# Dummy products from the first instruction, another order of the first transfers, two product steps behind the first expert group, and router values in PSUM

## The chip, the cores and the metric

The program runs on the 8 cores of one Trainium2 chip. Each core has TensorE (PE, matrix products; PEld is its weight load), VectorE (DVE), ScalarE (ACT), GpSimd (POOL) and SyncE (SP), which here only issues DMA transfers. On-chip memory is SBUF (128 partitions) and PSUM (8 banks of 2 KB per partition, where PE writes). The metric is the device time in microseconds (us) of the slowest of the 8 cores. Nothing is exchanged between cores: each computes 128 of the 256 tokens of one of 4 batches, and reads all weights itself.

## What is computed

Four layers, each an attention-like part and a feed-forward part, with a layernorm ahead of each and the input added after it. The change touches the first two parts.

```
x = x + L0_xattn(layernorm(x), ctx_512, W_k, b_k, gamma, beta)
x = x + L0_ffn(layernorm(x), router_weight, w_gate, w_up, w_down, ws_*, w_shared_gate)
x = x + L1_xattn(...);  x = x + L1_ffn(...)      # 16 heads; ternary weights
x = x + L2_xattn(...);  x = x + L2_ffn(...)      # thresholded neighbours; 8 small experts
x = x + L3_xattn(...);  x = x + L3_ffn(...)      # 16 heads; 16 experts and a shared one

L0_xattn: kv = ctx @ W_k.T + b_k;  out = p @ kv;  sim = out @ kv.T / 16
          attn = softmax((sim - mean) * rsqrt(var) * gamma + beta)
L0_ffn:   probs = softmax(x @ router_weight.T); the 4 largest of 16 are kept
          h = silu(x @ w_gate) * (x @ w_up) * score;  out = h @ w_down + sigmoid(.) * shared
L2_xattn: sim = Q K.T of ctx; of 256 values in a row the 76 largest are kept
```

## The kernel before

It is written engine by engine, each with its own instruction list in program order, and semaphores between them. One core's weights are 41.5 MB, streamed by SP in one hand-written order of transfers. SP stops at a transfer whose buffer is not free yet, and everything after it stops too.

**The start.** `l0_attention` is a chain of small products with PE, DVE and ACT taking turns. When it is done, X gets the first result, DVE writes the centred input (L811), PE transposes it (L420), DVE copies it to XT (L814), and PE forms the router logits (L513).

**The first feed-forward part, `ffn(0)`.** All 17 experts together are 28 blocks of 128 hidden columns, in NG = 7 groups g of 4. The weights of a group are a gate/up transfer of 1,024 KB into `ringGU` (4 slots) and a down transfer of 512 KB into `ringD` (4 slots). Group 0 is multiplied in float32 (L526). For groups 1 to 6 ("split") ACT rounds gate and up weights to float32r (`high`, two casts, L1156), DVE and POOL compute what is left (L909, L1368, L1359), and PE multiplies three times (L548). For g, PE's order is: split products of g, a product step if there is one, transposes of the hidden values of g-1 (L558), down products of g-2 (L566). ACT's order in pass g is: silu of g (L1214), copy of a product step (L1134 or L1139), the two casts for g+2, then the copy of the transposed values of g-1 (L1231). So when the weights of g+2 are late, ACT stands at their cast, the copy behind it is late, and with it PE's transposes of the next pass.

**Product steps (`fuse`).** The second attention multiplies its weights with each other ahead of need. Steps 0 to 7 of layer 0 take group by group (two steps each) from `rawB`, which the transfers "B" of 896 KB fill. Even steps are L444, odd ones L455. Before, steps 0 and 1 (FUSE_FIRST) stand at the end of `l0_attention`, steps 2 to 5 behind groups 2 to 5 (FUSE_FFN), steps 6 and 7 in `attention(0)`.

**The rounds (`neighbours`).** Between groups DVE finds the 76 largest of `SIM`, in 10 rounds of MAX8 and MATCH_REPLACE8 on `twork`, a copy of SIM made in round 0 (L893).

**The router.** ACT writes the exponentials to `pr` (L1192, L1193); DVE picks the largest and writes `pk` and `score` (L863 to L877). Both `pr` and `pk` are in SBUF. It is used in `ffn(0)` and in `ffn(1)`, the last part.

**Keeping PE busy.** `keep_clock(count, bank)` issues count/2 products of 128x256 whose result nobody reads.

## Time and profile before

| | |
|---|---|
| time, median of 3 runs | 231.49 us (230.23 to 231.65) |
| profiled execution, its own time | 230.95 us |
| its span, slowest core (core 1) | 229.1 us |
| spans of the eight cores | 224.7 to 229.1 us |
| PE, DVE, ACT, POOL busy (share of the span) | 198.6 (87%), 133.3 (58%), 119.1 (52%), 54.8 (24%) us |
| read from HBM | 41.53 MB, 182 GB/s over the span |
| chain that ended last | PE 52%, DVE 14%, DMA 11%, ACT 9%, issue 8% |

The time of an execution is that of the slowest core's span and some 1.85 us around it. A float32 product stands as two records. In a timeline row the first number is the start in us from the span's start, the second the length; in brackets stands how long the engine had been idle, and what ended that. A row of busy times by window gives the window, its length, the busy time of PE, PEld, DVE, ACT and POOL with their instruction counts, PE's granted clock as a share of 2.4 GHz, the busy share of the DMA engines, and their GB/s.

### The profile page before, as it was taken

What the parts mean: (1) busy time and instruction counts of PE and PEld (TensorE: products, weight loads), DVE (VectorE), ACT (ScalarE), POOL (GpSimd) and SP (SyncE); (2) the same over time, 40 slices, a digit from 0 to 9 for tenths busy, and PEclk for the clock granted to TensorE, in tenths of its full rate; (3) what the DMA queues carried; (4) which work ended last, traced back from release to release, by engine and by line L of the source; (5) the groups of instructions that cost most, each with busy time, mean ns of one, the idle gap of its engine ahead of it and who ended that gap; (6) DMA issues with size and microseconds to landing.
All of it is one profiled execution on the core that took longest, in us unless ns stands there. A gap on an engine that the chain in (4) does not pass through costs nothing.

```text
span 229.1 us, 4496 instructions; the slowest of 8 cores (224.7 to 229.1 us)
## 1 busy us (share of the span) xinstructions
PE 198.6 (87%) x1293; PEld 143.0 (62%) x1293; DVE 133.3 (58%) x383; ACT 119.1 (52%) x271; POOL 54.8 (24%) x42
## 2 busy tenths in 40 slices
PE   0987979999999989999886856988879789899995
PEld 0654447787878768777554635736646447488884
DVE  2351799878442548798557846311756536967720
ACT  2144649674243746854566536435896516546220
POOL 1001478585000000000001001009080001937400
PEclk9999999999999999999999979659999999999999
DMA  5999999999999999995850450000505000072300
GB/s 96 294 305 334 336 318 364 334 343 329 341 336 327 338 325 332 267 225 119 240 184 4 142 226 3 0 0 0 183 6 184 3 0 0 0 277 93 92 0 23
DMA packets 8615, 41.94 MB, mean 183 GB/s; under 512 B 1104, under 2 KB 1936, under 8 KB 6416
## 3 DMA queue, kind: packets, MB, share of 16 engines
q1 hardware_dynamic: 8592, 41.66, 56.6%
q8 instruction: 11, 0.18, 0.3%
q14 instruction: 12, 0.10, 0.1%
HBM read 41.53 MB, written 0.13 MB: 182 GB/s over the span
## 4 chain that ended last, share of the span: by engine, by line
PE 52%; DVE 14%; DMA 11%; ACT 9%; issue 8%; SPq 4%; DVEq 1%; POOL 1%; ACTq 0%; POOLq 0%
PE banks L566 11%; DMA ringGU<-in_w 11%; PE banks L548 10%; PE banks L604 3%; ACT WORK L1277 3%; PE banks L558 3%; PE banks L647 3%; PE banks L677 2%; PE banks L669 2%; PE banks L455 2%; PE banks L659 2%; DVE WORK L982 2%; PE banks L616 2%; PE banks L427 2%; PE banks L635 2%
## 5 line engine op out<-in xcount | busy, mean ns | idle before, releaser
L548 PE MATMUL banks<-WGr,XTr 128*128 128x512 f32 x144 | 37.9, 411 | 1.2 <-POOL WGr L1359 1.1
L548 PEld LDWEIGHTS banks<-WGr,XTr 128*128 128x128 f32 x144 | 26.8, 188 | 8.4 <-issue 2.6
L1359 POOL TENSOR_TENSOR WGr<-ringGU,WGr 128x1024 fp32r<-128x1024 f32 x12 | 29.4, 2448 | 3.4 <-ACT WGr L1156 3.4
L1156 ACT CAST WGr<-ringGU 128x1024 fp32r<-128x1024 f32 x24 | 24.6, 1048 | 9.5 <-PE banks L548 5.0
L566 PE MATMUL banks<-ringD,WORK 128*128 128x256 f32 x112 | 26.2, 379 | 0.0
L1377 POOL TENSOR_TENSOR rstd<-vare,minus_half 128x1 f32<-128x1 f32 x9 | 5.2, 583 | 80.8 <-ACT twork L1125 53.4
L566 PEld LDWEIGHTS banks<-ringD,WORK 128*128 128x128 f32 x112 | 20.3, 190 | 2.3
L1368 POOL TENSOR_TENSOR WGr<-ringGU,WGr 128x512 fp32r<-128x512 f32 x12 | 17.3, 1444 | 14.9 <-ACT WGr L1156 10.2
L982 DVE TENSOR_REDUCE WORK<-banks 128x2 f32<-128x512 f32 x16 | 11.1, 692 | 14.6 <-PE banks L647 13.1
L1277 ACT ACTIVATE WORK<-banks,WORK,rstd 128x256 f32<-128x256 f32 x32 | 17.9, 562 | 1.5
L923 DVE SCALAR_TENSOR_TENSOR WORK<-banks,score,WORK 128x176 f32<-128x176 f32 (+12 forms) x46 | 14.5, 373 | 5.3 <-PE banks L548 3.7
L990 DVE TENSOR_SCALAR WORK<-WORK 128x256 f32<-128x256 f32 x32 | 12.8, 400 | 3.4
L909 DVE TENSOR_TENSOR WGr<-ringGU,WGr 128x512 fp32r<-128x512 f32 x10 | 13.3, 1330 | 2.3 <-ACT WGr L1156 2.3
L647 PE MATMUL banks<-keys,queries 64*128 64x256 f32 x64 | 11.2, 425 | 3.7 <-ACT queries L1265 3.7
L1377 POOL TENSOR_TENSOR small<-vare,plus_half 128x1 f32<-128x1 f32 x1 | 0.5, 547 | 53.3 <-DVE vare L799 53.3
L659 PE MATMUL banks<-ident,WORK 128*128 128x128 f32 x64 | 10.1, 280 | 3.0 <-ACT WORK L1285 2.3
L1231 ACT COPY WORK<-banks 128x512 f32<-128x512 f32 x14 | 8.2, 584 | 8.4 <-PE banks L558 8.3
L1274 ACT ACTIVATE WORK<-WORK,rstd 128x2 f32<-128x2 f32 x16 | 4.8, 299 | 13.6 <-DVE WORK L982 10.1
L677 PE MATMUL banks<-PF,WORK 128*128 128x256 f32 x32 | 11.1, 429 | 0.1
L455 PE MATMUL banks<-rawB 128*64 128x256 f32 x64 | 10.0, 437 | 1.0 <-ACT rotated L1134 1.0
L1285 ACT COPY WORK<-banks 128x512 f32<-128x512 f32 x16 | 9.4, 587 | 2.4 <-PE banks L659 2.3
L659 PEld LDWEIGHTS banks<-ident,WORK 128*128 128x128 f32 x64 | 7.0, 141 | 5.8 <-issue 5.7
(231 smaller groups left out, 366.4 us busy)
## 6 DMA issues: line engine op xcount, KB each, us to landing
ringGU<-in_w SPq DMA_DIRECT2D x14, 1024.0 KB, 9.0
ringD<-in_w SPq DMA_DIRECT2D x14, 512.0 KB, 13.3
rawB<-in_B SPq DMA_DIRECT2D x4, 960.0 KB, 23.6
rawB<-in_B SPq DMA_DIRECT2D x4, 896.0 KB, 12.4
rawA<-in_A SPq DMA_DIRECT2D x4, 896.0 KB, 12.8
ringGU<-in_w1ffn SPq DMA_DIRECT2D x3, 1024.0 KB, 16.0
rawA<-in_Wq SPq DMA_DIRECT2D x4, 512.0 KB, 11.3
rawA<-in_Kq SPq DMA_DIRECT2D x4, 384.0 KB, 13.0
```

The costliest lines, as they stand in the source:

```text
L455: last = mm(bank[(q % 2) * C:(q % 2 + 1) * C, (q // 2) * D:(q // 2 + 1) * D], rKv[:, g, q, :], rWo[:, g, q, :], start=True, stop=True)
L548: last = mm(bank[:, :], XTr[:, x, k, :], WGr[:, m % 2, y, w, k * GW:(k + 1) * GW], start=(k == 0 and x + y == 0), stop=(k == KD - 1 and x ...
L566: last = mm(PB[6][:, 0:D], HT[:, n % 2, q * P:(q + 1) * P], ringD[:, ring_slot(f, g), q * D:(q + 1) * D], start=(g == 0 and q == 0), stop= ...
L647: last = mm(score_banks(l, t)[:, e, :], Q2[own, n % 2, :], keys[own, :], start=True, stop=True)
L659: last = tr(PB[7][:, (k * 2 + e) * P:(k * 2 + e + 1) * P], expw(l, t)[:, e, k * P:(k + 1) * P], ident[:, :])
L677: mm(PB[6][:, 0:D], CCT[:, n % 2, :], PF[:, t, :], start=(t == 0), stop=(t == PAIRS - 1)).then_inc(sem("y_done"), 1)
L923: last = v.scalar_tensor_tensor(hid[:, n % 2, lo:hi], PB[2 + n % 2][:, lo:hi], score[:, e:e + 1], sil[:, n % 2, lo:hi], ALU.mult, ALU.mult)
L982: v.tensor_reduce(nmx[:, n % 2, :], score_banks(l, t), AX.X, ALU.max, negate=True)\
L1156: sc.copy(WGr[:, m % 2, 0, w, :], ringGU[:, ring_slot(f, g), w * KD * GW:(w + 1) * KD * GW]).then_inc(sem(("gate_high", "up_high")[w]), 1)
L1277: sc.activation(expw(l, t)[:, e, :], score_banks(l, t)[:, e, :], ACT.Exp, bias=nmr[:, n % 2, e:e + 1], scale=rstd[:, 0:1], accum_out=esum[ ...
L1359: g_.tensor_tensor(WGr[:, m % 2, 1, 1, :], ringGU[:, ring_slot(f, g), o:2 * o], WGr[:, m % 2, 0, 1, :].bitcast(F32), ALU.subtract)\
L1368: g_.tensor_tensor(WGr[:, m % 2, 1, 0, GW:2 * GW], ringGU[:, ring_slot(f, g), GW:2 * GW], WGr[:, m % 2, 0, 0, GW:2 * GW].bitcast(F32), ALU ...
```

## The change

1. A filled tile AX_ is set first on DVE, and PE multiplies it with itself (`keep_clock` with a new argument `source`, results to bank 7): 6 products ahead of the first transposes, 1 at each of three places in `l0_attention`, 5 at its end, 1 behind the transposes of `ffn(0)`.
2. The transfers before `ffn(0)` and in it are put in another order; none is added or dropped, and the buffers' waits are the same.
3. Steps 0 and 1 leave `l0_attention`; steps 0 to 5 stand behind groups 1 to 6. ACT's first cast for group 1 moves from the end of `l0_attention` behind its copy XTr.
4. `odds` and `chosen`, two unused pieces of PSUM bank 6, take the place of `pr` and `pk` in both routers (`pr` stays for the small experts).
5. Round 0 of `neighbours` reads SIM itself; the copy to `twork` is gone.

```diff
+WARM_START = (12, 2, 2, 2, 10, 2)
-        pk = sb("pk", [P, E])
+        odds, chosen = banks[:, 6, 320:320 + EX], banks[:, 6, 352:352 + E]
-        FUSE_FIRST, FUSE_FFN, FUSE_FILL = range(2), {2: range(2, 3), 3: range(3, 4), 4: range(4, 5), 5: range(5, 6)}, range(6, 8)
+        FUSE_FFN, FUSE_FILL = {g: range(g - 1, g) for g in range(1, NG)}, range(6, 8)
...
-            def keep_clock(count, bank=PB[0]):
+            def keep_clock(count, bank=PB[0], source=keys):
...
-                    mm(bank[:, 0:S], keys[:, 0:P], keys[:, :], start=True, stop=True)
+                    mm(bank[:, 0:S], source[:, 0:P], source[:, :], start=True, stop=True)
...
             def l0_attention():
+                pe.wait_ge(sem("warm_set"), 1)
+                keep_clock(WARM_START[0], PB[7], AX_)
...
-                fuse(0, FUSE_FIRST)
+                keep_clock(WARM_START[4], PB[7], AX_)
...
                 centred_transposes(stage)
+                if f == 0:
+                    keep_clock(WARM_START[5], PB[7], AX_)
...
             def neighbours(r):
+                left = twork
                 if r == 0:
                     dve.wait_ge(sem("sim_copied"), 1)
-                    for t in range(LT):
-                        picked(v.tensor_copy(twork[:, t, :], SIM[:, t, :]))
+                    left = SIM
                 for t in range(LT):
-                    picked(v.max(best[:, t, :], twork[:, t, :]))
+                    picked(v.max(best[:, t, :], left[:, t, :]))
...
+            v.memset(AX_[:, :], 1.0).then_inc(sem("warm_set"), 1)
             v.memset(ones[:, :], 1.0).then_inc(sem("ones_set"), 1)
...
                 sc.copy(SIM[:, :, :].rearrange("p t s -> p (t s)"), PB[3][:, :]).then_inc(sem("sim_copied"), 1)
-                fuse(0, FUSE_FIRST)
-                high(0, 1, 0)
...
                 sc.copy(XTr[:, 0, :, :], XT[:, :, :]).then_inc(sem("xt_high"), 1)
+                if f == 0:
+                    high(0, 1, 0)
...
-                sc.activation(pr[:, 0:E], PB[6][:, 0:E], ACT.Exp, bias=nmax, scale=rstd[:, 0:1], accum_out=rsum)
+                sc.activation(odds[:, 0:E], PB[6][:, 0:E], ACT.Exp, bias=nmax, scale=rstd[:, 0:1], accum_out=rsum)
```

SP's list of transfers, from the first gate/up group to the one of group 3. `in_w` into ringGU are gate/up groups, into ringD down groups, `in_B` the weights of two product steps, `in_identb` a small table. Before:

```order
6 L342 DMA ringGU<-in_w 128x2048
7 L312 DMA rawB<-in_B 128x1792
8 L306 DMA mixing<-in_mixing 128x596
9 L342 DMA ringGU<-in_w 128x2048
10 L348 DMA ringD<-in_w 128x1024
11 L342 DMA ringGU<-in_w 128x2048
12 L348 DMA ringD<-in_w 128x1024
13 L312 DMA rawB<-in_B 128x1792
14 L348 DMA ringD<-in_w 128x1024
15 L306 DMA identb<-in_identb 128x128
16 L342 DMA ringGU<-in_w 128x2048
```

After:

```order
6 L343 DMA ringGU<-in_w 128x2048
7 L307 DMA mixing<-in_mixing 128x596
8 L343 DMA ringGU<-in_w 128x2048
9 L349 DMA ringD<-in_w 128x1024
10 L343 DMA ringGU<-in_w 128x2048
11 L313 DMA rawB<-in_B 128x1792
12 L349 DMA ringD<-in_w 128x1024
13 L343 DMA ringGU<-in_w 128x2048
14 L349 DMA ringD<-in_w 128x1024
```

The fourth gate/up group (group 3) now has one B transfer and two down groups ahead of it since group 0, where it had two B, three down groups and identb.

The same list up to gate/up group 6, the seventh. Before, from group 4 on (the other two small tables, cosq and sinq, stand ahead of it):

```order
17 L306 DMA cosq<-in_cosq 96x256
18 L306 DMA sinq<-in_sinq 96x256
19 L342 DMA ringGU<-in_w 128x2048
20 L348 DMA ringD<-in_w 128x1024
21 L312 DMA rawB<-in_B 128x1792
22 L342 DMA ringGU<-in_w 128x2048
23 L348 DMA ringD<-in_w 128x1024
24 L342 DMA ringGU<-in_w 128x2048
```

After:

```order
15 L343 DMA ringGU<-in_w 128x2048
16 L313 DMA rawB<-in_B 128x1792
17 L349 DMA ringD<-in_w 128x1024
18 L343 DMA ringGU<-in_w 128x2048
19 L349 DMA ringD<-in_w 128x1024
20 L313 DMA rawB<-in_B 128x1792
21 L343 DMA ringGU<-in_w 128x2048
```

Up to group 6 both lists hold the same groups and the same three B transfers; only the three small tables are behind it now.

PE's list at the last split group of `ffn(0)` (group 6, the L548 or L556 at the head), up to the down products of groups 5 and 6. Before:

```order
34 L548 MATMUL banks<-WGr,XTr 128x512 x12
35 L558 MATMUL banks<-ident,WORK 128x128 x4
36 L566 MATMUL banks<-ringD,WORK 128x256 x4
37 L558 MATMUL banks<-ident,WORK 128x128 x4
38 L566 MATMUL banks<-ringD,WORK 128x256 x8
```

After:

```order
39 L556 MATMUL banks<-WGr,XTr 128x512 x12
40 L456 MATMUL banks<-rawB 64x256 x4
41 L566 MATMUL banks<-ident,WORK 128x128 x4
42 L574 MATMUL banks<-ringD,WORK 128x256 x4
43 L566 MATMUL banks<-ident,WORK 128x128 x4
44 L574 MATMUL banks<-ringD,WORK 128x256 x8
```

Step 5, four products from rawB (L456), now stands behind the last group, where nothing stood.

## Rows read from the trace of the kernel before

**Rows 1.** Busy time by window, cores 1 and 3
```profile
120.00:187.00 67.00, 54.94 (x390) 36.13 (x390) 34.68 (x117) 37.83 (x98) 12.58 (x11) 0.90 0.18 64
...
120.00:187.00 67.00, 55.30 (x406) 36.64 (x406) 37.03 (x129) 39.08 (x104) 13.13 (x12) 0.97 0.20 64
```

**Rows 2.** Waits in the first 70 us, core 1: total, times, longest
```profile
ACT WGr L1156 <- DMA ringGU<-in_w: 4.6, 3, 3.1
```

**Rows 3.** The chain that ended last, in order of time: start, us, what
```profile
9.83 24.20 DMA ringGU<-in_w
...
36.78 0.63 PE banks L558 x4
...
39.14 2.80 PE banks L548 x12
41.94 1.01 PE banks L455 x8
...
57.35 2.81 PE banks L548 x12
...
62.75 3.47 PE banks L566 x16
```

**Rows 4.** Timeline of ACT, core 1, casts for groups 3, 5, 6
```profile
34.16 2.00 ACT L1156 CAST WGr<-ringGU 128x1024 fp32r<-128x1024 f32 x2 [3.13 <-DMA ringGU<-in_w]
...
44.75 2.00 ACT L1156 CAST WGr<-ringGU 128x1024 fp32r<-128x1024 f32 x2 [1.11 <-DMA ringGU<-in_w]
...
49.57 2.00 ACT L1156 CAST WGr<-ringGU 128x1024 fp32r<-128x1024 f32 x2
```

**Rows 5.** Timeline of ACT, core 4, at the casts for group 6
```profile
49.73 2.00 ACT L1156 CAST WGr<-ringGU 128x1024 fp32r<-128x1024 f32 x2 [0.46 <-DMA ringGU<-in_w]
```

**Rows 6.** DMA issues of the page: count, KB each, us to landing
```profile
rawB<-in_B SPq DMA_DIRECT2D x4, 896.0 KB, 12.4
...
ringGU<-in_w1ffn SPq DMA_DIRECT2D x3, 1024.0 KB, 16.0
...
cosq<-in_cosq SPq DMA_DIRECT2D x1, 96.0 KB, 22.4
...
identb<-in_identb SPq DMA_DIRECT2D x1, 32.0 KB, 21.5
```

**Rows 7.** Busy time by window, core 1, inside ffn(0)
```profile
40.00:50.00 10.00, 10.00 (x65) 7.65 (x64) 8.40 (x28) 6.95 (x13) 7.50 (x4) 1.00 0.99 337
```

**Rows 8.** Timeline of SP and ACT, core 1: ternary weights
```profile
52.25 0.47 SPq L352 DMA_DIRECT2D ringGU<-in_w1ffn  x1
...
75.13 1.06 ACT L1237 ACTIVATE MF<-ringGU 128x1024 f32<-128x1024 f32 x1
```

**Rows 9.** Timeline of PE and DVE, core 1, in the first 20 us
```profile
6.05 0.66 PE L412 MATMUL banks<-ident,XN 128*128 128x128 f32 x2 [6.05 <-DVE XN L805]
...
15.12 0.48 DVE L851 SCALAR_TENSOR_TENSOR X<-WORK,small,X 128x256 f32<-128x256 f32 x1
...
17.71 1.97 PE L455 MATMUL banks<-rawB 128*64 128x256 f32 x8 [1.00 <-ACT rotated L1134]
...
19.61 0.69 PE L420 MATMUL banks<-ident,XN 128*128 128x128 f32 x2
```

**Rows 10.** The same chain view, two dummy products of attention(1)
```profile
158.90 0.87 PE banks L427 x4
```

**Rows 11.** Busy time by window, core 1: PE stands, then the clock falls
```profile
133.00:134.00 1.00, 0.00 (x0) 0.00 (x0) 1.00 (x4) 0.06 (x1) 0.00 (x0) 1.00 1.01 360
134.00:139.00 5.00, 3.96 (x30) 3.08 (x30) 1.71 (x5) 1.53 (x3) 0.00 (x0) 0.66 0.23 87
```

**Rows 12.** Timeline of DVE, core 1: a statistic from SBUF, from PSUM; pk
```profile
3.70 0.43 DVE L797 BATCH_NORM_STATS2 st<-X 128x6 f32<-128x256 f32 x1 [2.35 <-DMA X<-in_x]
...
11.27 0.43 DVE L841 BATCH_NORM_STATS2 st<-banks 128x6 f32<-128x256 f32 x1 [1.19 <-PE banks L490]
...
26.75 2.26 DVE L870 TENSOR_TENSOR pk<-pr,rest 128x16 f32<-128x16 f32 x1
```

More of the change, by code:

```diff
@@ L359, in _ @@
             gate_up_group(0, 0)
-            b_weights(0, 0)
             load(mixing[:, :], "mixing", "mixing_loaded")
@@ L364, in _ @@
             gate_up_group(0, 2)
+            b_weights(0, 0)
             down_group(0, 1)
+            gate_up_group(0, 3)
+            down_group(0, 2)
+            gate_up_group(0, 4)
             b_weights(0, 1)
-            down_group(0, 2)
-            load(identb[:, :].bitcast(U16), "identb", "late_loaded")
-            gate_up_group(0, 3)
+            down_group(0, 3)
+            gate_up_group(0, 5)
+            down_group(0, 4)
+            b_weights(0, 2)
+            gate_up_group(0, 6)
+            down_group(0, 5)
+            a_weights(0, 0)
+            b_weights(0, 3)
+            down_group(0, 6)
             for dst, name in ((cosq[:, :, :], "cosq"), (sinq[:, :, :], "sinq")):
                 load(dst, name, "rope_loaded")
-            gate_up_group(0, 4)
-            down_group(0, 3)
-            b_weights(0, 2)
-            gate_up_group(0, 5)
-            down_group(0, 4)
-            gate_up_group(0, 6)
-            a_weights(0, 0)
-            down_group(0, 5)
-            b_weights(0, 3)
-            down_group(0, 6)
             a_weights(0, 1)
@@ L387, in _ @@
             quantized_weights(WQ_ORDER[2])
+            load(identb[:, :].bitcast(U16), "identb", "late_loaded")
             for g in range(NHG):
@@ L481, in l0_attention @@
                 mm(PB[1][0:C, 0:S], wkaug, ctxT, start=True, stop=True).then_inc(sem("kvT_done"), 1)
+                keep_clock(WARM_START[1], PB[7], AX_)
                 pe.wait_ge(sem("kv_copied"), 1)
@@ L487, in l0_attention @@
                 mm(PB[3][0:C, 0:C], wq2, wk2, start=True, stop=True).then_inc(sem("n2_done"), 1)
+                keep_clock(WARM_START[2], PB[7], AX_)
                 pe.wait_ge(sem("l0_out_copied"), 1)
@@ L497, in l0_attention @@
                 mm(PB[2][0:C, 0:S], n2, ctxT[0:C, :], start=True, stop=True).then_inc(sem("uT_done"), 1)
+                keep_clock(WARM_START[3], PB[7], AX_)
                 pe.wait_ge(sem("uT_copied"), 1)
@@ L861, in router @@
                 dve.wait_ge(sem("logits_exp"), f + 1)
-                v.tensor_scalar(gexp, pr[:, E:EX], 1.0, None, ALU.add)
+                v.tensor_scalar(gexp, odds[:, E:EX], 1.0, None, ALU.add)
                 v.reciprocal(rinv, rsum)
-                remaining(pr[:, 0:E], E, 0, TOPK)
+                remaining(odds[:, 0:E], E, 0, TOPK)
                 v.reciprocal(kept, gexp)
-                link(v.match_replace(rest[:, :], cand[:, 0, :], pr[:, 0:E], 0.0))
+                link(v.match_replace(rest[:, :], cand[:, 0, :], odds[:, 0:E], 0.0))
                 v.tensor_scalar(score[:, E:EX], kept, rstd[:, 0:1] if f == 0 else rstd2, None, ALU.mult)
                 if f == 0:
-                    link(v.tensor_tensor(pk[:, :], pr[:, 0:E], rest[:, :], ALU.subtract))
-                    link(v.tensor_scalar(score[:, 0:E], pk[:, :], rinv, rstd[:, 0:1], ALU.mult, ALU.mult))
+                    link(v.tensor_tensor(chosen[:, :], odds[:, 0:E], rest[:, :], ALU.subtract))
+                    link(v.tensor_scalar(score[:, 0:E], chosen[:, :], rinv, rstd[:, 0:1], ALU.mult, ALU.mult))
                 else:
                     v.tensor_scalar(scaled, rinv, rstd2, None, ALU.mult)
-                    link(v.scalar_tensor_tensor(pk[:, :], pr[:, 0:E], 1.0, rest[:, :], ALU.mult, ALU.subtract, accum_out=amax))
+                    link(v.scalar_tensor_tensor(chosen[:, :], odds[:, 0:E], 1.0, rest[:, :], ALU.mult, ALU.subtract, accum_out=amax))
                     link(v.tensor_scalar(amax, amax, rinv, 1e-9, ALU.mult, ALU.max))
                     link(v.reciprocal(xr, amax))
-                    v.tensor_scalar(score[:, 0:E], pk[:, :], xr, scaled, ALU.mult, ALU.mult).then_inc(sem("scored"), 1)
+                    v.tensor_scalar(score[:, 0:E], chosen[:, :], xr, scaled, ALU.mult, ALU.mult).then_inc(sem("scored"), 1)
                     dve.wait_ge(sem("scored"), 1)
@@ L1189, in ffn @@
                 sc.copy(XTr[:, 0, :, :], XT[:, :, :]).then_inc(sem("xt_high"), 1)
+                if f == 0:
+                    high(0, 1, 0)
                 act.wait_ge(sem("logits_max"), f + 1)
                 act.wait_ge(sem("rstd_ready"), 3 if f == 0 else 9)
-                sc.activation(pr[:, 0:E], PB[6][:, 0:E], ACT.Exp, bias=nmax, scale=rstd[:, 0:1], accum_out=rsum)
-                sc.activation(pr[:, E:EX], PB[6][:, E:EX], ACT.Exp, scale=minus_rstd).then_inc(sem("logits_exp"), 1)
+                sc.activation(odds[:, 0:E], PB[6][:, 0:E], ACT.Exp, bias=nmax, scale=rstd[:, 0:1], accum_out=rsum)
+                sc.activation(odds[:, E:EX], PB[6][:, E:EX], ACT.Exp, scale=minus_rstd).then_inc(sem("logits_exp"), 1)
                 if f == 0:
```

2 lines of the change are left out of this document (1 added, 1 removed).

## The prediction

> **What bounds the kernel now.** I read the busy times by stage first, then the waits of the first 70 us, the chain that ended last, and the timelines of ACT, SP and PE around what the chain names.
>
> The page gives PE 87% of the span, but that says little about the first 66 us, where the change acts. The waits there [rows 2] show ACT at its cast of gate/up weights waiting three times for a transfer. The chain [rows 3] says the same: one piece of 24.2 us is the transfer of group 3's gate/up weights, and from its landing at 34.1 on the chain is nearly all PE work. The timeline of ACT [rows 4] has the landings: group 3 at 34.16 after 3.13 us of standing, group 5 at 44.75 after 1.11, group 6 no later than 49.57, where no wait stands. On core 4, whose landings of groups 3 and 5 are within 0.4 us of these, ACT does wait for group 6, until 49.73 [rows 5]. Meanwhile the DMA engines are 0.99 busy at 337 GB/s [rows 7]. So in this stage two bounds lie close together: PE, and the order in which a saturated queue delivers.
>
> From a landing to PE's next split group there is a fixed path through ACT's order: two casts, the copy of the transposed values, PE's transposes (36.78), the down products, and the split products at 39.14 [rows 3, 4]. That is 39.14 - 34.16 = 4.98 us.
>
> The later stages: the attention behind ffn(0) is PE, DVE and ACT work in turn. Between 120 and 187 us the clock makes the difference between cores [rows 1]: 0.90 on core 1 against 0.97 on core 3, and the first has a span of 229.1 where the second has 224.7.
>
> **The order of transfers.** Ahead of group 3 one B transfer, one down group and identb are taken away: 896 + 512 + 32 = 1,440 KB [rows 6] (a down group is half of a gate/up group's 1,024), or 1.475 MB, at 337 GB/s [rows 7] 4.4 us. Group 3 lands at 34.16 - 4.4 = 29.8, and its split products can begin at 29.8 + 4.98 = 34.8 instead of 39.14. From there PE goes on without a stop, as before. From group 3 to group 6 it took 57.35 - 39.14 = 18.2 us [rows 3]; each of the three passes keeps one product step, even for odd or odd for even, which differ by 0.2. So PE would reach group 6 at 34.8 + 18.1 = 52.9, 4.4 us earlier.
>
> But group 6 must have landed. Ahead of it both orders hold the same groups and B transfers; only identb and the two rope tables are gone, 32 + 2 x 96 = 224 KB [rows 6], 0.7 us. It lands at 49.6 - 0.7 = 48.9, and the same path of 4.98 us leads to 53.9. The later of the two, 53.9, counts: group 6 begins 57.35 - 53.9 = 3.45 us earlier, not 4.4. What is late next is thus the last gate/up transfer, and PE stands about 1 us behind group 5. Groups 4 and 5 land 1,120 KB or 3.4 us earlier, so at about 34.6 and 41.4; with 4.98 that is 39.6 and 46.4, where PE is ready at 40.9 and 46.9: just in time.
>
> Moving B back has its own edge. Step 2 behind group 3 needs the second B transfer, which now comes right behind group 4: 896 KB or 2.7 us later, 37.3, where PE gets there at 34.8 + 2.8 = 37.6. Behind SP's wait for down buffer 0 stand the third B transfer and group 6; that wait ends with the down products of group 0 at about 34.6, with group 5's transfer still running until 41.4, so the queue does not run dry. The tables cosq and sinq now stand behind the last down group, identb behind the ternary weights; their readers come in the next two parts.
>
> **The product steps.** Steps 0 and 1 held PE ahead of the transposes of ffn(0): X was ready at 15.12, the transposes began at 19.61, behind step 1's 1.97 us [rows 9]. That frees some 3 us, but what follows, groups 0 to 2, ends in ACT's wait of 3.13 us for group 3. It hides everything that gets faster ahead of it, and with the landing now at 29.8 it needs some 4.4 us of speed-up ahead of it to stay the bound. I count 3.2 (steps 0 and 1 out of the way) plus the 3.13 already there: 6.3 is more than 4.4, so the landing still bounds. Of the moved steps, the one behind group 6 is new work on the path: 1.01 us, the price of an odd step at full clock [rows 3]. From group 6 on nothing covers it: PE's chain runs to the last down products (62.75, 3.47 us) without a wait [rows 3]. So **+1.0**.
>
> **The dummy products.** The clock column grants 1.00 from the start, but an odd step takes 1.97 us there [rows 9] and 1.01 later [rows 3]: PE works at half speed, 1.2 GHz, until about 25 us. One dummy costs 0.87 / 2 = 0.44 us at full speed [rows 10], twice that at half. Six stand ahead of the first transposes, which began at 6.05 [rows 9]: 6 x 0.87 = 5.2 us from about 1.5, so 6.7 at worst, 0.7 late; if the clock rises on the way they are done before 6.05. The other nine stand in gaps where PE waits for DVE or ACT, 3.9 us at full speed. At full speed the start gets 1 to 2 us shorter, at half speed up to 2 longer. Either way group 3's landing covers it: the margin is 6.3 - 4.4 = 1.9. I take **0**.
>
> **Router and rounds.** In ffn(0), pk took 2.26 us [rows 12] for 16 columns; that stall may go, and the copy of SIM does. Both lie ahead of group 3's landing: 0. In ffn(1) the router is on the path to the first hidden values. Five of its DVE instructions now read PSUM. A statistic over 256 columns took 0.43 us from SBUF and 0.43 from PSUM [rows 12], so I take 0, with 0.3 as the other end if each cost 0.06 more.
>
> That other end is also what the Trainium skill would charge. Its page "VectorE: DVE Perf Modes", section "The TRN2 errata", gives a fixed part of 58 cycles from SBUF and 120 from PSUM at 0.96 GHz, 0.065 us an instruction; by that rule the sum would be 0.3 us higher. The two equal statistics of this trace disagree with it.
>
> **The sum.** -3.45 + 1.0 + 0 + 0 = -2.4 us. On core 1: 229.1 - 2.4 = 226.7, and the execution's own time 230.95 - 2.4 = 228.5. That execution was 0.5 below the median of 231.49, against which I set the forecast: 231.49 - 2.4 = **229.1 us**. Behind 66 us everything moves with it: the ternary weights, for one, were issued at 52.25 and landed some 16 us later [rows 6, 8], at 68, and were read at 75.13; this cover of 7 us is larger than the shift.
>
> **The rivals.**
>
> *Group 6 is no bound.* If the small tables cost more than their bytes (many small packets) or ACT's path is shorter, PE's own pace decides: -4.4 + 1.0 = -3.4, 228.1 us. For it: core 1 showed no wait at group 6 [rows 4]. Against it: core 4 did [rows 5]. 0.15.
>
> *The gain is given back inside ffn(0).* Group 6 lands no earlier (then 49.6 + 4.98 = 54.6, 2.75 less 1.0), B arrives late behind group 3, and the new router adds 0.3: -1.2, about 230.3 us. Or PE stands so long ahead of group 3 that its clock falls: it is through with group 2 some 3 us before the path from the landing lets it go on. On core 1 PE did nothing from 133 to 134, and from 134 to 139 the clock was 0.66 in the mean [rows 11], that is 0.34 / 0.5 x 5 = 3.4 us at 1.2 GHz. Such a fall costs half of that, 1.7; PE has 53.9 - 52.9 = 1.0 to spare, so 0.7 remains: 229.8. The Trainium skill's page "TensorE: Matmul & The Clock Gate", section "HAM oscillation", speaks for this: PE waiting for a transfer goes back to the half clock. Together 0.22.
>
> *Slower.* The stretch from 120 to 187 us decides which core is slowest. At 0.90 and 0.97 the two cores spent 13.4 and 4.0 us at half clock (a tenth of 67 us, and 0.03 of it, times two) [rows 1], and their spans differ by 4.4. A shift by 2.4 us puts PE's gaps elsewhere against these falls. If the slowest core fell so much more often that another 9 us were at half clock, +4.5 would turn the sum to +2.1, 233.6 us; it decides from 5 us on. Nothing in the change makes gaps there, so 0.06.
>
> *The change does nothing.* Both the landing of group 6 and the new step would have to cancel, -2.4 to 0: 231.5 us. 0.05, as 1,440 KB less ahead of group 3 is hard to hide.
>
> **How the numbers follow.** The forecast, -2.4 with 0.8 either way for the landing, holds the rest, 0.52. About 1% (2.3 us) is what a measurement of this kernel can tell from no change, and the forecast lies on that line. Faster by over 1%: half of the forecast's 0.52, the 0.15 of the first rival, and 0.06 for a kinder clock: 0.47. Slower by over 1%: 0.06. Within 1%: 0.47. For the range: 228.1 less 0.6 for the spread of the runs gives 227.5, and at the top 231.2 takes in the gain given back and leaves the slower case and most of no change out.
>
> **What would show it.** Right: ACT's cast for group 3 at about 30 instead of 34.2, its last wait for group 6 at about 49, split products of group 6 at about 54, the X of ffn(0) at about 64 instead of 66.3, and from there the same distances. L455's first step at 1.0 us would show the clock up. Wrong: group 6's cast far from 49; PE standing behind group 3 for B; the first casts for group 3 later than its landing, so that the start and not the queue bounds; or the later stretches of an undisturbed core not moving along.

## The result, and the profile after

| | before | after |
|---|---|---|
| time, median | 231.42 us (4 runs, 230.23 to 231.65) | **241.9 us** (4 runs, 240.62 to 242.25) |
| ratio after to before | | 1.047, interval 1.038 to 1.056 |
| span of the slowest core | 229.1 us (core 1) | 238.7 us (core 5) |
| spans of the eight cores | 224.7 to 229.1 us | 224.3 to 238.7 us |
| PE, DVE, ACT busy on the slowest core | 198.6, 133.3, 119.1 us | 220.4, 128.0, 120.1 us |
| chain that ended last | PE 52%, DMA 11% | PE 67%, DMA 9% |

The change made the kernel slower by 4.7%. I had forecast 229.1 us within 227.5 to 231.2, so the time is outside the range and on the other side of no change. Ratios here leave out executions in which the cores of one die ran slower than those of the other throughout; where a kernel itself brings that about, I also count its executions above 238 us.

Spans and mean granted clocks of the cores after the change:

```profile
core 0: 237.7 us, clock 0.865
core 1: 236.6 us, clock 0.868
core 2: 226.6 us, clock 0.985
core 3: 226.7 us, clock 0.970
core 4: 237.3 us, clock 0.862
core 5: 238.7 us, clock 0.861
core 6: 225.3 us, clock 0.985
core 7: 224.3 us, clock 0.992
```

Four cores are within the range of before or just below it; the other four are 10 to 14 us longer than these, with a lower clock. The page of core 5 shows where (40 slices of 6 us; tenths of 2.4 GHz):

```profile
PE 220.4 (92%) x1323; PEld 159.6 (67%) x1323; DVE 128.0 (54%) x382; ACT 120.1 (50%) x271; POOL 55.4 (23%) x42
PEclk9999888888888876888888888758888999999999
PE 67%; DMA 9%; DVE 8%; issue 6%; ACT 5%; SPq 3%; POOL 1%; DVEq 0%; ACTq 0%; POOLq 0%
```

From the fifth slice to the 31st the clock is mostly neither of the two levels that the kernel before shows (1.00 and 0.50), but one between. The busy times by window (columns as in [rows 1]) have its size. Core 5, and under it core 2:

```profile
14.00:22.00 8.00, 7.76 (x30) 4.71 (x29) 4.55 (x23) 5.35 (x13) 3.03 (x3) 1.00 1.00 323
22.00:24.00 2.00, 0.87 (x4) 0.41 (x3) 0.01 (x1) 1.99 (x4) 1.66 (x1) 0.83 0.97 300
24.00:66.00 42.00, 41.71 (x217) 32.36 (x217) 24.89 (x86) 22.66 (x36) 20.59 (x10) 0.81 0.99 327
66.00:120.00 54.00, 52.45 (x405) 40.78 (x403) 28.83 (x67) 27.06 (x75) 0.55 (x1) 0.79 0.80 246
```
```profile
24.00:66.00 42.00, 38.09 (x219) 29.37 (x218) 24.34 (x86) 21.40 (x35) 20.09 (x10) 0.96 1.00 327
66.00:120.00 54.00, 50.37 (x468) 38.05 (x466) 34.22 (x75) 30.25 (x87) 0.55 (x1) 1.00 0.88 276
```

0.81 is 13/16 of full speed, 1.95 GHz. Core 5 did 405 matrix instructions between 66 and 120 us in 52.45 us of busy time, core 2 did 468 in 50.37. What this costs is read between the first result X of `ffn(0)` and the results of the two attentions behind it (timeline of DVE; starts in us):

| | X of ffn(0) | X of attention(0) | X of attention(1) | end of the span |
|---|---|---|---|---|
| before, core 0 | 65.96 | 119.86 | 182.75 | 224.9 |
| after, core 7 (full clock) | 65.00 | 118.91 | 182.09 | 224.3 |
| after, core 5 (0.81) | 67.77 | 129.51 | 196.50 | 238.7 |

So against core 7 core 5 loses 2.8 us in `ffn(0)`, 7.8 in `attention(0)`, 3.8 up to the end of `attention(1)`, and nothing in `ffn(1)` (42.2 us on both). The clock is 1.00 again from about 182 us (not 190, as an expectation below says), in the middle of PE's work. Core 5:

```profile
180.00:182.00 2.00, 2.00 (x13) 1.12 (x10) 1.41 (x5) 0.83 (x3) 0.46 (x1) 0.81 0.53 66
182.00:184.00 2.00, 2.00 (x19) 1.33 (x18) 1.65 (x6) 1.38 (x5) 0.00 (x0) 0.97 0.78 307
```

The part that I had reasoned about went mostly as the prediction has it. ACT on core 2, casts for groups 3 and 6, which answer to [rows 4]:

```profile
29.07 1.99 ACT L1165 CAST WGr<-ringGU 128x1024 fp32r<-128x1024 f32 x2 [2.88 <-DMA ringGU<-in_w]
...
49.57 1.99 ACT L1165 CAST WGr<-ringGU 128x1024 fp32r<-128x1024 f32 x2 [4.70 <-DMA ringGU<-in_w]
```

Group 3 is there at 29.1 (28.98 to 29.92 on the eight cores) instead of 34.16, and group 6 has become the long wait, 4.70 us, where no wait stood on core 1 before. Its weights come at 49.45 to 50.52.

### The profile page after: what moved, and what is told of

It reads as the page before. It is cut to its first block, busy times and chain, and to the rows that moved or that the text cites. A ratio compares the mean times of both kernels' runs of the same rounds, so it can differ in the third digit from the quotient of the medians.

```text
span 238.7 us, 4554 instructions; the slowest of 8 cores (224.3 to 238.7 us)
## 1 busy us (share of the span) xinstructions
PE 220.4 (92%) x1323; PEld 159.6 (67%) x1323; DVE 128.0 (54%) x382; ACT 120.1 (50%) x271; POOL 55.4 (23%) x42
## 4 chain that ended last, share of the span: by engine, by line
PE 67%; DMA 9%; DVE 8%; issue 6%; ACT 5%; SPq 3%; POOL 1%; DVEq 0%; ACTq 0%; POOLq 0%
PE banks L574 11%; PE banks L556 10%; DMA ringGU<-in_w 9%; PE banks L655 4%; PE banks L638 4%; PE banks L624 4%; PE banks L685 4%; PE banks L612 4%; PE banks L677 4%; PE banks L667 4%; PE banks L566 3%; PE banks L456 3%; PE banks L428 2%; PE banks L643 2%; PE banks L534 1%
## 5 line engine op out<-in xcount | busy, mean ns | idle before, releaser
L556 PE MATMUL banks<-WGr,XTr 128*128 128x512 f32 x144 | 40.0, 429 | 1.2 <-POOL WGr L1368 1.1
L556 PEld LDWEIGHTS banks<-WGr,XTr 128*128 128x128 f32 x144 | 28.8, 202 | 8.4 <-issue 2.5
L574 PE MATMUL banks<-ringD,WORK 128*128 128x256 f32 x112 | 28.8, 408 | 0.0
L1368 POOL TENSOR_TENSOR WGr<-ringGU,WGr 128x1024 fp32r<-128x1024 f32 x12 | 28.4, 2364 | 1.4 <-ACT WGr L1165 1.4
L574 PEld LDWEIGHTS banks<-ringD,WORK 128*128 128x128 f32 x112 | 22.1, 206 | 2.9
L1377 POOL TENSOR_TENSOR WGr<-ringGU,WGr 128x512 fp32r<-128x512 f32 x12 | 18.9, 1571 | 21.6 <-ACT WGr L1165 16.7
L1286 ACT ACTIVATE WORK<-banks,WORK,rstd 128x256 f32<-128x256 f32 x32 | 17.8, 562 | 1.5
L655 PE MATMUL banks<-keys,queries 64*128 64x256 f32 x64 | 12.8, 481 | 1.9 <-ACT queries L1274 1.7
L667 PE MATMUL banks<-ident,WORK 128*128 128x128 f32 x64 | 11.5, 310 | 2.0 <-ACT WORK L1294 2.0
L428 PE MATMUL banks<-AXsum 128*128 128x256 f32 x30 | 10.6, 499 | 1.6 <-DVE AXsum L1114 1.6
L677 PE MATMUL banks<-WORK,values 128*64 128x128 f32 x128 | 11.5, 305 | 0.0
```

What stands on the lines that cost most here:

```text
L428: mm(bank[:, 0:S], source[:, 0:P], source[:, :], start=True, stop=True)
L556: last = mm(bank[:, :], XTr[:, x, k, :], WGr[:, m % 2, y, w, k * GW:(k + 1) * GW], start=(k == 0 and x + y == 0), stop=(k == KD - 1 and x ...
L574: last = mm(PB[6][:, 0:D], HT[:, n % 2, q * P:(q + 1) * P], ringD[:, ring_slot(f, g), q * D:(q + 1) * D], start=(g == 0 and q == 0), stop= ...
L655: last = mm(score_banks(l, t)[:, e, :], Q2[own, n % 2, :], keys[own, :], start=True, stop=True)
L667: last = tr(PB[7][:, (k * 2 + e) * P:(k * 2 + e + 1) * P], expw(l, t)[:, e, k * P:(k + 1) * P], ident[:, :])
L677: last = mm(PB[5][e * C:(e + 1) * C, 0:P], values[:, k, :], PT[:, n % 2, k, e, :], start=(k == 0), stop=(k == LT - 1))
```

## The experiments

The theory after the result (Theory 1 in the expectations): the fifteen dummy products bring PE to full speed for group 0, on all cores, and the load of that start makes the chip grant 0.81. Rivals: it is the load of the dummies themselves (Theory 4); it is the step of load at the very start of the program, on all cores at once (Theory 3); it is the new order of transfers or the moved steps, which keep PE fed (Theory 2); or it is a disturbance of that chip.

The first thing to look at is group 0, eight float32 products of 128x512 (the L534 rows). On core 5 after the change:

```profile
17.56 3.68 PE L534 MATMUL banks<-ringGU,XT 128*128 128x512 f32 x8
```

Before, the same products took 5.42 to 6.39 us, at half speed or partly so. Core 1:

```profile
21.83 5.42 PE L526 MATMUL banks<-ringGU,XT 128*128 128x512 f32 x8
```

The table counts, for each kernel, the cores of the profiled execution that did group 0 in 3.68 us, those at 0.81 between 32 and 48 us, and the executions above 238 us.

| kernel | group 0 in 3.68 us | cores at 0.81 | above 238 us |
|---|---|---|---|
| before, in all four chip sessions | 0 of 8 | 0 | 4 of 62 |
| after | 8 | 4 | 4 of 4 |
| e1: after, no dummies | 0 | 0 | 1 of 12 |
| e3: after, first six dummies | 0 | 0 | 0 of 11 |
| e10: after, ten dummies | 0 | 0 | 0 of 4 |
| e4: after, last nine dummies | 8 | 4 | 4 of 4 |
| e6: after, dummies multiply zeros | 8 | 6 | 6 of 6 |
| e11: after, group 6 earlier | 8 | 8 | 4 of 4 |
| e2: before, ten dummies | 4 | 0 | 2 of 10 |
| e5: before, fifteen dummies | 8 | 0 | 6 of 11 |
| e7: after, half of group 0 | 8 (1.96 us) | 0 | 1 of 10 |
| e13: after, group 0 multiplies zeros | 8 | 0 | 1 of 4 |
| e8, e14: e1, group 6 earlier | 0 | 0 | 2 of 10 |
| e9, e15: e8, step 5 moved | 0 | 0, 2 | 7 of 12 |
| e16: e15, first six dummies | 0 | 2 | 6 of 6 |
| e12: e1, old order of transfers | 0 | 0 | 4 of 5, two of them with a slow pair |

A disturbance of one chip is not the cause: beside e6 the kernel before has 2 of 19 above 238 in the same session and e6 6 of 6, beside e11 it has 2 of 7 and e11 4 of 4. But the kernel before is not free of it: in each of its four executions above 238 a pair of cores has a mean clock of 0.81 to 0.91, of which no profile was kept.

### Without the dummies, and with a part of them (e1, e3, e4, e10)

```diff
-WARM_START = (12, 2, 2, 2, 10, 2)
+WARM_START = (0, 0, 0, 0, 0, 0)
```

> The changed kernel without any of its fifteen dummy products; all else of the change stays. In the changed kernel four cores (0, 1, 4, 5) granted PE only 0.81 of full speed from about 22 us to about 190 and needed 236.6 to 238.7 us, while the other four needed 224.3 to 226.7. Theory 1 (the dummy products bring PE to full speed at once, and group 0's products at full speed on all cores together bring the lower clock): without them no core falls to 0.81, all spans are 222 to 227, the time is 228 to 230 us. Theory 2 (the other parts, denser product work in ffn(0) or the new order of transfers, bring it): still 0.81 on some cores, 240 to 242 us.

Measured: median 232.4 us over all twelve executions, 230.5 over the five that the ratio uses; ratio 0.996 (0.991 to 1.002). No core of the profiled execution is at 0.81: the ten microseconds are gone, and with them the whole difference to before. What is left of the change is worth next to nothing, not the 2.4 us of the forecast. Casts for groups 5 and 6 on core 1, and the clock in PE's wait behind them:

```profile
42.04 1.99 ACT L1165 CAST WGr<-ringGU 128x1024 fp32r<-128x1024 f32 x2 [3.29 <-DMA ringGU<-in_w]
50.23 1.99 ACT L1165 CAST WGr<-ringGU 128x1024 fp32r<-128x1024 f32 x2 [4.65 <-DMA ringGU<-in_w]
```
```profile
50.00:52.00 2.00, 0.64 (x16) 0.50 (x12) 0.62 (x2) 1.76 (x2) 0.58 (x1) 1.00 0.97 311
52.00:54.00 2.00, 1.15 (x6) 1.09 (x7) 2.00 (x9) 2.00 (x6) 2.00 (x2) 0.85 0.97 327
54.00:56.00 2.00, 2.00 (x6) 1.55 (x6) 2.00 (x9) 0.30 (x1) 1.52 (x1) 0.50 0.97 319
```

PE stands ahead of group 6 and then runs at 0.50 for a while. On the three cores where this happens X of `ffn(0)` is ready at 66.20, 66.40 and 67.03; on the five others at 64.85 to 65.50 (before, 65.95 to 67.03). The slowest core counts, and it is one of the three: 229.9 us, where it was 229.1.

```diff
-WARM_START = (12, 2, 2, 2, 10, 2)
+WARM_START = (12, 0, 0, 0, 0, 0)
```

> The changed kernel with only the six dummy products ahead of the first transposes. Theory 1: if the clock stays up until group 0, 0.81 on some cores and 240 to 242 us; if it falls back in the gaps of l0_attention, group 0 runs at half speed and the time is 228 to 230. Theory 3 (the step of load from nothing at 1.6 us on all cores at once is what brings it): 0.81 on some cores, however group 0 runs. Theory 2: 240 to 242 us.

Measured: 230.97 us, ratio 0.995 (0.991 to 0.999), none of 11 above 238. The clock is back at half by group 0, which took 5.06 to 6.65 us.

```diff
-WARM_START = (12, 2, 2, 2, 10, 2)
+WARM_START = (0, 2, 2, 2, 10, 2)
```

> The changed kernel without the six dummy products at the very start, with the other nine. Theory 1: the five at the end of l0_attention bring the clock up at some time before or in group 0 on part of the cores; those whose group 0 is at full speed fall to 0.81: 232 to 242 us. Theory 3: no core at 0.81, 228 to 230 us. Theory 2: 240 to 242 us.

Measured: 248.2 us, all four above 247. The nine run at half speed, so group 0 begins only at 23.9 to 25.6, 6 to 8 us late, but at full speed; 0.81 follows at 29 to 30. The fall moved with group 0, and not with the program's start. It ended later too, at 188 to 189. Together with e3, whose six first dummies make the same start and bring no execution above 238, this rules out the step of load at the start. Cores 0, 1, 6 and 7 this time:

```profile
core 1: 247.1 us, clock 0.859
core 2: 228.0 us, clock 0.985
...
core 6: 248.7 us, clock 0.850
```

```diff
-WARM_START = (12, 2, 2, 2, 10, 2)
+WARM_START = (12, 2, 2, 2, 0, 2)
```

> The changed kernel without the five dummy products at the end of l0_attention, with the other ten. Theory 1 (group 0 at full speed on all cores together): the gap of some 2 us ahead of the transposes decides; where the clock is still up at group 0 on all cores, 0.81 follows and 240 to 243 us; where it has fallen on most, 229 to 236 us. Theory 5 (the long unbroken run of dummies and products from the start counts, not group 0): with the run broken no core at 0.81 though group 0 is at full speed, 228 to 232 us.

Measured: 233.0 us, none above 238, but group 0 took 5.1 to 6.6 us. I had wanted it at full speed with a gap ahead of it, to see whether an unbroken run of PE matters. It wasn't, so this run only joins e1 and e3.

### The dummies on the old kernel (e2, e5)

```diff
-                    mm(bank[:, 0:S], keys[:, 0:P], keys[:, :], start=True, stop=True)
+                    mm(bank[:, 0:S], source[:, 0:P], source[:, :], start=True, stop=True)
...
+                keep_clock(WARM_START[0], PB[7], AX_)
...
+                if f == 0:
+                    keep_clock(WARM_START[5], PB[1], AX_)
```

> The kernel before with ten of the dummy products and nothing else of the change: six ahead of the first transposes, one at each of three places in l0_attention, one behind the transposes of ffn(0) (to bank 1). Theory 1: some cores fall to 0.81 soon after group 0's products, 240 to 245 us. Theory 2: no core at 0.81, 231 us as before, since group 3's transfer hides a faster start.

Measured: 233.3 us, ratio 1.007 (1.003 to 1.011), two of ten at 245 and 247. With steps 0 and 1 at their old place these ten leave group 0 at full speed on four cores only.

```diff
                 fuse(0, FUSE_FIRST)
+                keep_clock(WARM_START[4], PB[1], AX_)
```

> The kernel before with all fifteen dummy products and nothing else of the change; the five stand behind product steps 0 and 1, just ahead of the transposes of ffn(0). With ten of them (e2_dummies_alone) the clock had fallen back to half by group 0, and the time was 231.5 to 235.4 us with two executions of ten at 245 to 247. Theory 1 (group 0 at full speed on all cores together brings 0.81): now group 0 runs at full speed on all cores, 0.81 on some of them from some 5 us behind its start, 240 to 248 us in nearly every execution. Theory 2 (order of transfers or moved steps needed too): 231 to 235 us as in e2_dummies_alone.

Measured: six of eleven executions between 244.7 and 253, five between 230.3 and 232.5. The old order of transfers, the old product steps and the old router are all in place, so none of these is needed: **the dummies alone bring the loss**, but here only in every second execution (6 of 11, where the kernel before has 2 of 19 in the same session), where after the change it is every one. The profiled execution is one of the five, with group 0 at full speed on all eight cores, so full speed there is not sufficient. Its cores began group 0 over 2.2 us (23.3 to 25.5), against 1.2 after the change (16.7 to 17.8); but in e4, four of four above 247, it was 1.7 (23.9 to 25.6). Whether it matters how closely the cores go together I did not test.

### Whose load it is (e6, e7, e13)

```diff
-            v.memset(AX_[:, :], 1.0).then_inc(sem("warm_set"), 1)
+            v.memset(AX_[:, :], 0.0).then_inc(sem("warm_set"), 1)
```

> The changed kernel with the dummy tile filled with 0 instead of 1; the same instructions. Theory 1 in its form that the dummies only bring up the clock and the load is group 0's: 0.81 as in the changed kernel, 240 to 243 us. Theory 4 (the dummies' own load counts): zeros load the array less, so fewer cores at 0.81 or none, 228 to 235 us.

Measured: 242.1 us, six of six, ratio 1.049 (1.041 to 1.057): as after the change. Whether the dummies multiply ones or zeros makes no difference.

```diff
-                        for k in range(KD):
+                        for k in range(1 if n == 0 else KD):
...
-                                      start=(k == 0), stop=(k == KD - 1))
+                                      start=(k == 0), stop=(n == 0 or k == KD - 1))
```

> The changed kernel with two of the four products of group 0 (the second half of the 256 input columns is left out for its 512 hidden columns), so 2 x 0.85 us less of float32 product work at full speed. Theory 1: the load of group 0 is halved, and 0.81 comes less often or not, 229 to 235 us. If instead full speed of PE as such on all cores within ffn(0)'s start is enough, 0.81 stays: 240 to 243 us.

Measured: 231.5 us, ratio 0.998 (0.994 to 1.001), one of ten above 238:

```profile
17.37 1.96 PE L534 MATMUL banks<-ringGU,XT 128*128 128x512 f32 x4
```

```diff
+                    if n == 0:
+                        pe.wait_ge(sem("zero_set"), 1)
...
-                            last = mm(bank[:, :], XT[:, k, :], ringGU[:, ring_slot(f, g), (w * KD + k) * GW:(w * KD + k + 1) * GW],
+                            last = mm(bank[:, :], XT[:, k, :], MF[:, 0, 0:GW] if n == 0 else ringGU[:, ring_slot(f, g), (w * KD + k) * GW:(w * KD + k + 1) * GW],
...
+            g_.memset(MF[:, 0, 0:GW], 0.0).then_inc(sem("zero_set"), 1)
```

> The changed kernel with the four products of group 0 reading a tile of zeros as moving operand instead of its gate/up weights: the same instructions at the same times, but group 0's hidden values are zero. If the load of real data in the array brings 0.81: no core at 0.81, 228 to 232 us. If the issue of full-speed float32 products on all cores together is enough, whatever the data: 0.81 on some cores from about 22 us, 240 to 243 us.

Measured: 232.8 us, one of four above 238. In the profiled execution group 0 is at full speed at the same place, with the same number of products, all dummies there, and the clock stays, here core 0:

```profile
16.93 3.68 PE L536 MATMUL banks<-MF,XT 128*128 128x512 f32 x8
```
```profile
24.00:66.00 42.00, 38.73 (x238) 29.77 (x238) 25.87 (x91) 22.06 (x37) 20.55 (x11) 1.00 1.00 336
```

Only the numbers that group 0 multiplies, and the zeros that come of them, differ from the changed kernel; these zeros reach PE as hidden values at some 25.5 us, behind the fall of the changed kernel at 21 to 22. So in the changed kernel the fall depends on group 0's float32 products on real weights, at full speed. That it is their load which draws the clock down is my reading of it; no run measures a load. The dummies matter by that speed: on the changed kernel, with group 0 slow, e1, e3 and e10 have 1 of 27 above 238, with none, six or ten of the dummies; with group 0 fast and whole, the changed kernel, e4, e6 and e11 have 18 of 18. Four executions of e13 are few, and one of them is above 240, with one pair of cores at a mean clock of 0.86.

### The order of the transfers (e8, e14, e11, e12)

Without dummies, group 6's transfer put ahead of the third B transfer:

```diff
-WARM_START = (12, 2, 2, 2, 10, 2)
+WARM_START = (0, 0, 0, 0, 0, 0)
...
-            b_weights(0, 2)
             gate_up_group(0, 6)
+            b_weights(0, 2)
```

> The changed kernel without dummy products (as e1_no_dummies: 232.4 us median, 0.996 of before) and with group 6's gate/up transfer issued ahead of the third B transfer instead of behind it. Theory of the lost gain: in e1_no_dummies ACT waits 3.7 to 4.7 us for group 6, whose cast is at 49.4 to 50.4 as before, so X of ffn(0) is at 65 instead of 66, and at 66.2 to 67.0 on cores whose clock falls in that wait. With 896 KB less ahead of it group 6 lands 2.7 us earlier, cast at about 47.2, PE does not stand, no fall there; X at 63 to 63.7 on every core, time about 1.5 us below e1_no_dummies. Rival: the third B transfer, needed by step 4 behind group 5 at about 49, lands later, and PE stands there instead: X at 64.5 to 65.5, no gain.

Measured: **227.5 us** (227.32 to 227.65), ratio 0.983 (0.981 to 0.986). Group 6 comes 3.5 us earlier than in e1 (46.10 to 46.86 against 49.41 to 50.38), PE no longer stands long enough for its clock to fall in `ffn(0)`, and X is ready at 62.37 to 63.43. Core 5:

```profile
46.31 2.00 ACT L1165 CAST WGr<-ringGU 128x1024 fp32r<-128x1024 f32 x2 [1.47 <-DMA ringGU<-in_w]
```
```profile
62.37 0.42 DVE L951 SCALAR_TENSOR_TENSOR X<-banks,X 128x256 f32<-128x256 f32 x1 [3.25 <-PE banks L574]
```

The same kernel in a later session:

> The same kernel as e8_six_before_b (no dummy products, group 6's transfer ahead of the third B), more rounds, beside e15 on one chip. If the order's gain holds: 227 to 228 us, 0.980 to 0.986 of before. If its four executions were lucky: some at 232 and more, 0.985 to 1.0.

Measured: 226.9 us, ratio 0.982 (0.977 to 0.986), with two of six at 240.5 and 240.6. Where no cores fall to 0.81 this version beats the kernel before by 1.7 to 1.8%, but 2 of its 10 executions are above 240.

Both together, all dummies and group 6 earlier:

> The changed kernel with all its dummy products and only group 6's transfer moved ahead of the third B transfer (e8_six_before_b has the same without the dummies: 227.52 us). Theory 1: 0.81 as in the changed kernel, since group 0 is the same: 238 to 243 us; the better order wins at most 1.5 us of it. If the wait for group 6 were what keeps the clock low, the time would be 226 to 228 us.

Measured: 242.8 us, four of four above 240; in the profiled execution all eight cores are at 0.81 by 24 us, X at 67.4 to 68.0. The better order gives nothing on a core at 0.81: PE is the bound there, not the landing.

The old order under the rest of the change, without dummies (the diff leaves out the third B transfer and the two other tables, which go back too):

```diff
+            b_weights(0, 0)
...
-            gate_up_group(0, 3)
+            b_weights(0, 1)
...
+            load(identb[:, :].bitcast(U16), "identb", "late_loaded")
+            gate_up_group(0, 3)
```

> The changed kernel without dummy products (as e1_no_dummies, 232.4 us median) and with the order of transfers of the kernel before. My sum of the prediction, without the order's -3.45 us: step 5 on the chain behind group 6 costs 1.0, group 3's cast is at 34.0 as before, X of ffn(0) at 67.0 to 67.8, time about 232.5 us. Rival: the freed start and rounds are worth something by themselves, X at 66.0 to 66.5, about 231.4 us.

Measured: 239.2 us (233.8 to 243.95), on a chip where the kernel before had up to 239.8. Two of the five executions have a pair of cores at a mean clock of 0.89, so the times say little, and the reading goes by the profiled execution, which has no core at 0.81. ACT waits for group 3 for 3.8 to 6.1 us. Core 4, its cast and the windows around it:

```profile
35.51 1.99 ACT L1165 CAST WGr<-ringGU 128x1024 fp32r<-128x1024 f32 x2 [6.13 <-DMA ringGU<-in_w]
```
```profile
34.00:36.00 2.00, 0.00 (x0) 0.00 (x0) 0.00 (x0) 0.49 (x1) 0.00 (x0) 1.00 1.00 354
36.00:38.00 2.00, 0.00 (x0) 0.00 (x0) 1.34 (x5) 2.00 (x4) 1.30 (x1) 0.79 1.00 332
38.00:66.00 28.00, 27.87 (x151) 21.84 (x151) 18.08 (x64) 15.31 (x25) 15.15 (x8) 0.89 0.95 296
```

PE does nothing for over 4 us, then works at half clock; X is ready at 71.46. On cores 5 and 1, where the clock did not fall to half here, X is at 67.31 and 67.33, against 64.85 to 65.50 on such cores in e1. So the new order is needed once the product steps have left the front: without it their removal makes a longer wait, and on six of eight cores the clock falls with it.

### The step behind group 6 (e9, e15, e16)

e8 with step 5 in `attention(0)`, in place of two of its dummy products:

```diff
-        FUSE_FFN, FUSE_FILL = {g: range(g - 1, g) for g in range(1, NG)}, range(6, 8)
+        FUSE_FFN, FUSE_FILL = {g: range(g - 1, g) for g in range(1, NG - 1)}, range(6, 8)
...
-                keep_clock(WARM_ATTENTION_NORM[l])
+                if l == 0:
+                    fuse(0, range(5, 6))
...
                     tables_for(ACT.Exp)
+                    fuse(0, range(5, 6))
```

> e8_six_before_b (227.52 us, 0.983 of before) with product step 5 taken from behind group 6, where it stands on PE's chain, and put ahead of the transposes of attention(0), in place of two dummy products of 0.87 us there. If the step costs its 1.01 us on the chain, X of ffn(0) is at 61.5 to 62.4 instead of 62.4 to 63.4, and the time 226.3 to 226.8 us. Rival: PE's time there is bound by what comes after the X (copies on ACT), and nothing is won: 227.5 us.

Measured: 225.8, 227.3, 234.9 and 247.1 us; the ratio, 0.982 (0.960 to 1.004), decides nothing. The profiles do: X at 62.04 in the mean of the cores, 62.93 in e8, and the step is gone from behind group 6. The step on the chain costs 0.9 us. e14 and e15, in one session, have 62.61 and, on the six cores at 1.00, 61.81: 0.8.

The same kernel again, and with the first six dummies:

> The same kernel as e9_step5_behind (as e8, with step 5 off the chain), more rounds. If step 5 costs 1.0 us on the chain: 1 us below e14, 226 to 227 us, 0.976 to 0.982 of before. If taking two dummies away ahead of attention(0) lets the clock fall: above e14.

> As e15_step5_again with the six dummy products ahead of the first transposes. In e3_first_six the clock had fallen back by group 0, and no execution was at 0.81. If that holds and group 3's transfer hides the start: the same as e15, 226 to 227 us. If the earlier start brings group 0 to full speed on some cores: executions at 240 and more.

Measured: e15 has 226.1 and 226.5 us in two executions and 239.5 to 243.6 in six; e16 is above 240 in six of six. Here group 0 took 5.1 to 6.7 us, half speed at least in part, and two cores of the profiled execution fall to 0.81 all the same, later, at 26 to 28 us. Core 2 of e15:

```profile
22.00:26.00 4.00, 4.00 (x23) 2.70 (x23) 1.88 (x6) 3.54 (x6) 3.33 (x3) 1.00 1.02 328
26.00:28.00 2.00, 2.00 (x22) 1.79 (x19) 2.00 (x10) 0.64 (x2) 2.00 (x1) 0.88 0.98 354
28.00:66.00 38.00, 38.00 (x187) 29.82 (x187) 21.17 (x74) 19.81 (x30) 16.80 (x9) 0.81 0.99 331
```

So group 0 at full speed is the occasion in the changed kernel, not the only one there is. What the occasion is in e15 and e16 is not shown: in e15 PE has no gap from 22 to 28 us on any of the eight cores, and only two fell. e14 and e15 are the same program up to 54 us, long after that fall, and yet 2 of 10 executions (e8 with e14) against 7 of 12 (e9 with e15) are above 238; with so few executions that may be chance, and it is left open.

## Why the prediction was wrong, point by point

**The dummy products, "I take 0": the step that failed.** I costed them by PE's time alone and asked only whether group 3's landing covers it. It does: with them or without, group 3's cast is at 29 to 30. What I left out is that they change the clock of everything behind them. The term measured: +11.4 us (241.9 against 230.5, the undisturbed executions of e1; 9.5 against the 232.4 of all twelve), by a clock of 0.81 on four cores of the profiled execution, from 21 or 22 to 182 us. The profile before had a hint: group 0 takes 5.4 to 6.4 us there, so PE comes up to full speed inside it or behind it, and all that follows at 1.00 had only been seen with that start.

**"Slower", 0.06.** I gave a chance to more falls to half clock between 120 and 187 us, and wrote that nothing in the change makes gaps there. That stretch is longer by 3.8 us on core 5, but at 0.81 and not by gaps; most of the loss lies earlier. The sign was that of this rival, the mechanism and the place were not.

**Order of the transfers, -3.45.** The mechanism held, landing by landing. Group 3: 29.8 forecast, 29.0 to 29.9 measured; split products of group 3 on core 5 at 34.85, against 34.8. Group 6 is the next bound, as forecast, but at 49.9 on core 7 and not 48.9. The rate was 327 GB/s between 24 and 66 us on cores 2 and 5, where I had taken 337, which core 1 has over the same stretch before; why it is lower is open. The path behind the landing was right: on core 7 cast 49.88, split products 54.51 (a start by the timeline; before, 34.16 and 38.79, also 4.63). So X came at 65.0 on undisturbed cores, 1.0 later than forecast. Then the mis-sized wait had a second effect: 4.3 to 4.75 us of ACT's standing left PE idle for about 2 us, not 1, and on two of the four cores that were not at 0.81 (2 and 6) the clock fell to half behind it. Core 2:

```profile
50.00:52.00 2.00, 0.00 (x0) 0.00 (x0) 1.28 (x4) 2.00 (x4) 1.24 (x1) 1.00 1.01 340
52.00:54.00 2.00, 1.81 (x9) 1.56 (x10) 2.00 (x11) 1.64 (x5) 2.00 (x2) 0.76 0.99 290
54.00:56.00 2.00, 2.00 (x6) 1.64 (x5) 2.00 (x8) 0.00 (x0) 0.86 (x1) 0.50 0.98 299
```

Its X is at 66.34, where core 1 of [rows 3] had 66.33 and core 2 itself 67.03, so little or nothing was gained there. This is my rival "the gain is given back inside ffn(0)" (0.22), with the fall ahead of group 6 where I had put it ahead of group 3. Without the dummies it is also what happens (e1, ratio 0.996): the order of the change by itself is worth less than its landings say. The Trainium skill's page "TensorE: Matmul & The Clock Gate", section "HAM oscillation", has a PE that waits for a transfer going back to the half clock; these rows and those of e12 agree.

**The first rival, group 6 is no bound (0.15).** Refuted by the wait of 4.70 us at its cast. It is close to true in e8, where the wait is 0.9 to 1.5 us, and there the gain exceeds my forecast: X 3.5 us earlier than before (62.93 against 66.44 in the mean).

**Product steps, +1.0.** Right: 0.9 by e9 against e8, 0.8 by e15 against e14. That steps 0 and 1 leave the front and gain nothing there is right too: the time went into ACT's wait for group 3, 1.4 to 2.9 us after the change where the landing is 5.0 earlier on core 1 (29.16 against 34.16). By my count, 6.3 - 4.4, it had to be 1.9.

**Router and rounds, 0.** Right within what the rows resolve. `pk` became short, on core 2:

```profile
20.59 0.17 DVE L878 TENSOR_TENSOR banks<-banks,rest 128x16 f32<-128x16 f32 x1
```

It was 2.26 us [rows 12], and it is covered, as forecast. From X of `attention(1)` to the end, with `ffn(1)`'s router in PSUM, core 7 takes 42.2 us and core 0 before the change 42.1 to 42.2. The other end of that term, 0.3 by the Trainium skill's page "VectorE: DVE Perf Modes", section "The TRN2 errata", is not seen.

## What to carry to other kernels

Don't cost work that keeps PE warm at nothing because a wait hides it. On a kernel that runs on all cores, ask also what PE does right behind it at full speed, and look at the granted clock of every core over many executions, since one profile can show none of it. When a transfer is moved forward, find the next one that is waited for and move that one as well, before PE's wait costs it the clock (e8 has 0.983 of the time before, e1 0.996).
